# A four-layer graph network on eight cores: two queues issue the first loads, idle matmuls fill the start, the node softmax runs on all partitions, and every engine's parts are reordered

### What does this kernel compute?

```python
def norm(x): m = mean(x, -1); return (x - m) / sqrt(var(x, -1) + 1e-5)
# x: (64, 128, 256), adj: (64, 128, 128), float32
# layer 0
Xw = x @ Wv + bv
e = leaky_relu(Xw @ aw[:d] (columns) + Xw @ aw[d:] (rows) + ab, 0.2)
T = adj * exp(e); T = T / (sum(T, -1) + 1e-12)
x = norm(x + relu(x @ Wk[0] + T @ x @ Wk[1] + T @ T @ x @ Wk[2] + sum(bk)))
# layer 1, 8 heads of 32
Xp = x @ Wp + bp; Xc = Xp @ C.T
x = norm(x + relu(tanh(adj * (Xc @ Xp.T)) @ Xp))
# layer 2: one weight per node
q, k = x @ Wqk.T; v = x @ W_v.T
w = softmax(sum((q @ k.T / 8) * adj, -1), over the nodes)
x = norm(x + w * v)
# layer 3: three graph convolutions
h = relu(adj @ x @ W1 + b1); h = relu(adj @ h @ W2 + b2); x = norm(x + adj @ h @ W3 + b3)
```

### What does the change do?

Five things. (1) ScalarE issues the three first weight loads (the two halves of the first weights, and Wv joined with the small vectors), SyncE the rest, in a new order; the second weights are loaded and split by halves. (2) `start` and `start_bias` move behind the second half of lane 0's first product, and two groups of three idle matmuls are added around them. (3) The node weights are spread by two transposes of broadcast columns, so that all 128 partitions hold every node's weight, the softmax is taken on all partitions, and the second turn (`c_wcol`) is gone. (4) The scale of the scores moves from a scaled identity into a VectorE instruction, so the scaled identity goes. (5) The lists of parts of TensorE, ScalarE and VectorE are reordered throughout.

```diff
-        WARM = 10
+        WARM = 10, 3, 3
 # SyncE's list
             for c in range(C):
                 sp.dma_start(l0.xa_t[:, c], xT[0][:, c]).then_inc(xt0_loaded[c], 16)
-                part = slice(W_Z + c * D, W_Z + (c + 1) * D)
-                sp.dma_start(w_raw[:, part], wraw[:, part]).then_inc(w0_loaded[c], 16)
-            sp.dma_start(vectors[:], cols).then_inc(vectors_loaded, 16)
-            sp.dma_start(wv_t[:], wvT).then_inc(wv_loaded, 16)
-            load_weights(1)
+            for c in range(C):
+                sp.dma_start(w_raw[:, W_Y2 + c * Y2W:W_Y2 + c * Y2W + D], wraw[:, W_Y2 + c * D:W_Y2 + (c + 1) * D])\
+                  .then_inc(chunk_loaded[1][c], 16)
             load_xt(l1)
+            load_weights(2)
+            load_adj(l0)
+            load_xt(l2)
...
 # TensorE
             def c_wt(t):
                 pe.wait_ge(wsum_ready, t.at(1))
-                pe.matmul(t.bank(0)[0:G, D:D + P], t.wsum[:], scaled[:], start=True, stop=True).then_inc(wt_mm, 1)
-
-            def c_wcol(t):
-                pe.wait_ge(wnorm_ready, t.at(1))
-                pe.matmul(t.bank(1)[:, D:D + G], t.wnorm, ident[0:G, 0:G], start=True, stop=True).then_inc(wcol_mm, 1)
+                for b in range(G):
+                    w_b = t.wsum[:, b:b + 1].broadcast_to([P, P])
+                    mm = pe.transpose(t.bank(b)[:, D:D + P], w_b, ident[:])
+                mm.then_inc(wt_mm, 1)
...
-            warm()
+            warm(WARM[0])
             has_weights(0, 0)
             a_xw1(l0, 0, [0])
             a_xw1(l0, 1, [0])
-            start()
-            start_bias()
+            warm(WARM[1])
             has_weights(0)
             a_xw1(l0, 0, [1])
             a_xw1(l0, 1, [1])
+            start()
+            start_bias()
+            warm(WARM[2])
+            has_consts()
             has_weights(1)
             a_y2(l0, 0)
             a_y2(l0, 1)
             a_y2(l1, 0)
...
 # ScalarE
+            def load_first():
+                for c in range(C):
+                    part = slice(W_Z + c * D, W_Z + (c + 1) * D)
+                    act.dma_start(w_raw[:, part], wraw[:, part]).then_inc(chunk_loaded[0][c], 16)
+                act.dma_start(wv_cols[:], wvT).then_inc(wv_loaded, 16)
...
                 act.wait_ge(wmin_ready, t.at(1))
-                act.activation(t.wexp, t.bank(0)[0:G, D:D + P], exp, bias=t.wmin[:], scale=-1.0,
-                               accum_out=t.wden[:]).then_inc(wexp_ready, 1)
+                for b in range(G):
+                    act.activation(t.wexp[:, b:b + 1], t.wsum[:, b:b + 1], exp, bias=t.wmin[:, b:b + 1], scale=-1.0)
+                for b in range(G):
+                    op = act.activation(t.exp_rows[:, b], t.bank(b)[:, D:D + P], exp, bias=t.wmin[:, b:b + 1], scale=-1.0,
+                                        accum_out=t.wden[:, b:b + 1])
+                op.then_inc(wexp_ready, 1)
...
+            load_first()
+            start()
             xa_hi(l0, [0])
+            split_weights(0, 0)
             xa_hi(l0, [1])
-            start()
-            split_weights(0, 0)
             split_weights(0, 1)
             split_weights(1, 0)
             split_weights(1, 1)
+            split_weights(1, 2)
+            xa_hi(l1)
             split_weights(2)
...
 # VectorE
-                dve.tensor_tensor(t.qak, t.qk[:, :, 0:E], t.ps[:, :, QKVW:QKVW + E], ALU.mult)\
-                   .then_inc(qak_ready, 1)
+                dve.scalar_tensor_tensor(t.qak, t.qk[:, :, 0:E], -E ** -0.5, t.ps[:, :, QKVW:QKVW + E],
+                                         ALU.mult, ALU.mult).then_inc(qak_ready, 1)
...
-                dve.tensor_reduce(t.wmin[:], t.bank(0)[0:G, D:D + P], AX_X, ALU.min).then_inc(wmin_ready, 1)
+                dve.tensor_reduce(t.wmin[:], t.ps[:, :, D:D + P], AX_X, ALU.min).then_inc(wmin_ready, 1)
...
-                    op = dve.scalar_tensor_tensor(t.yb[:, b, :], t.bank(b)[:, 0:D], t.bank(1)[:, D + b:D + b + 1],
+                    op = dve.scalar_tensor_tensor(t.yb[:, b, :], t.bank(b)[:, 0:D], t.wnorm[:, b:b + 1],
```

More of the change, by code:

```diff
@@ L129, in __init__ @@
         self.qak = z.take(G, E)
-        w = Carve(sb(f"softmax{n}", [G, 2 * P]))
-        self.wexp, self.wnorm = w.take(P), w.take(P)
+        self.exp_rows = z.take(G, P)
+        self.wexp = sb(f"wexp{n}", [P, G])
+        self.wnorm = sb(f"wnorm{n}", [P, G])
         self.wsum = sb(f"wsum{n}", [P, G])
-        self.wmin = sb(f"wmin{n}", [G, 1])
-        self.wden = sb(f"wden{n}", [G, 1])
-        self.wrec = sb(f"wrec{n}", [G, 1])
+        self.wmin = sb(f"wmin{n}", [P, G])
+        self.wden = sb(f"wden{n}", [P, G])
+        self.wrec = sb(f"wrec{n}", [P, G])
         self.rsum = sb(f"rsum{n}", [P, G])
@@ L169, in build @@
         w_lo = sb("w_lo", [P, W_END], F32R)
-        wv_t = sb("wv_t", [P, C, D])
-        vectors = sb("vectors", [P, COLS])
-        at = Carve(vectors)
+        wv_cols = sb("wv_cols", [P, C * D + COLS])
+        at = Carve(wv_cols)
+        wv_t = at.take(C, D)
         aw_c, bv_c, bp_c, b1_c, b2_c, ab_c = (at.take(*shape) for shape in COLUMNS)
@@ L191, in build @@
         wv_loaded = sem("wv_loaded")
-        vectors_loaded = sem("vectors_loaded")
         bias_zeroed = sem("bias_zeroed")
         bias_loaded = sem("bias_loaded")
-        w0_loaded = [sem(f"w0_chunk{c}_loaded") for c in range(C)]
-        w_loaded = [None] + [sem(f"w{n}_loaded") for n in range(1, 8)]
+        chunk_loaded = [[sem(f"w{n}_chunk{c}_loaded") for c in range(C)] for n in range(2)]
+        w_loaded = [None, None] + [sem(f"w{n}_loaded") for n in range(2, 8)]
         w_hi_ready = [sem(f"w{n}_hi_ready") for n in range(8)]
@@ L644, in c_out, with warm @@
                           skip_group_check=True).then_inc(o_mm, 1)
-            def warm():
+            def warm(times):
                 pe.wait_ge(consts, 3)
-                for _ in range(WARM):
+                for _ in range(times):
                     pe.matmul(l2.quarter(0, 0), ones[:], ones[:], start=True, stop=True)
             def start():
-                pe.wait_ge(vectors_loaded, 16)
                 pe.wait_ge(wv_loaded, 16)
@@ L697, in _ @@
             a_y2(l1, 0)
-            has_consts()
+            a_y2(l1, 1)
+            has_weights(2)
             a_si(l0)
-            a_y2(l1, 1)
             a_xw1(l1, 0)
-            has_weights(2)
+            a_si(l1)
             a_xw1(l1, 1)
-            a_si(l1)
-            a_rsum(l0)
             has_bias_rows()
             a_xw0(l0, 0)
+            a_rsum(l0)
+            a_xw0(l1, 0)
+            a_rsum(l1)
             a_rt(l0)
-            a_xw0(l1, 0)
-            a_xw0(l0, 1)
-            a_ty2(l0)
+            a_xw0(l1, 1)
+            a_rt(l1)
             a_y2(l2, 0)
-            a_rsum(l1)
             a_y2(l2, 1)
[L715 to L720, removed]
             a_y2(l3, 0)
             a_y2(l3, 1)
-            a_rsum(l2)
[L724 to L737, removed]
+            a_ty2(l0)
+            a_xw0(l0, 1)
+            a_si(l2)
+            a_xw1(l3, 0)
+            a_si(l3)
+            a_ty2(l1)
+            a_tz(l0)
+            a_rsum(l2)
+            a_xw1(l2, 0)
             a_xw1(l3, 1)
             a_rsum(l3)
+            a_rt(l2)
+            a_tz(l1)
+            a_xw0(l2, 0)
+            a_xw1(l2, 1)
+            a_ty2(l2)
+            a_rt(l3)
+            a_x1t(l0)
+            has_c()
+            a_xw0(l2, 1)
+            has_weights(3)
+            a_tz(l2)
+            a_ty2(l3)
+            a_xpt(l0)
+            a_xw0(l3, 0)
+            a_xw0(l3, 1)
+            a_x1t(l1)
+            a_tz(l3)
+            a_xct(l0)
             a_xp(l0)
-            a_xct(l0)
-            a_rt(l3)
             a_xpt(l1)
             a_scores(l0, 0)
+            a_x1t(l2)
             a_xp(l1)
-            a_ty2(l3)
             a_xct(l1)
-            a_xw0(l3, 0)
             a_scores(l0, 1)
-            a_x1t(l2)
-            a_xw0(l3, 1)
-            a_tz(l3)
             a_scores(l1, 0)
+            a_x1t(l3)
             a_xpt(l2)
@@ L760, in _ @@
             a_scores(l1, 1)
+            a_scores(l2, 0)
             a_xh(l0)
             a_xpt(l3)
-            a_scores(l2, 0)
+            a_scores(l2, 1)
             a_xht(l1, 0)
@@ L767, in _ @@
             a_xct(l3)
-            a_scores(l2, 1)
+            a_xh(l1)
             b_x2t(l0)
-            a_xh(l1)
-            a_scores(l3, 0)
-            has_weights(4)
             a_xht(l2, 0)
             a_xht(l2, 1)
+            has_weights(4)
+            a_scores(l3, 0)
+            a_xh(l2)
             b_qkv(l0, 0)
-            a_xh(l2)
+            has_weights(5)
             a_scores(l3, 1)
@@ L783, in _ @@
             a_xht(l3, 0)
+            a_xht(l3, 1)
             b_qkv(l1, 0)
-            c_wcol(l0)
-            a_xht(l3, 1)
+            a_xh(l3)
             b_qkv(l2, 0)
-            a_xh(l3)
             b_qkv(l1, 1)
@@ L791, in _ @@
             c_ak(l1)
+            c_ax(l0)
```

(207 more changed lines are left out.)

54 lines of the change are left out of this document (17 added, 37 removed).

### What does the profiler show before the change?

One profiled execution on the slowest core, in us unless ns is written; L12 is line 12 of the kernel. 1 busy time (PEld: TensorE's weight loads), 2 busy tenths in 40 slices (PEclk: granted clock), 3 DMA queues, 4 the chain that ended last, 5 costly groups with the idle time before them and its releaser, 6 DMA issues.

```text
span 123.3 us, 2458 instructions; the slowest of 8 cores (120.9 to 123.3 us)
## 1 busy us (share of the span) xinstructions
PE 114.1 (93%) x940; PEld 104.2 (84%) x940; DVE 83.0 (67%) x251; ACT 60.1 (49%) x125; POOL 17.8 (14%) x36
## 2 busy tenths in 40 slices
PE   6899999999999999999988989998999999999920
PEld 6888999999999988887967867986888999999800
DVE  0315623648691873879779997899887965297891
ACT  4404530614155772839685544126538294987300
POOL 7007000000220020020020220040031020121260
PEclk9999999999999999999999999999999999999999
DMA  3799899300000000000000000000000000002205
GB/s 84 174 242 308 267 240 252 114 0 0 3 5 0 0 3 5 0 0 0 5 0 0 0 5 0 0 0 0 8 0 0 0 0 5 0 4 81 85 0 170
DMA packets 5590, 6.35 MB, mean 52 GB/s; under 512 B 966, under 2 KB 4294, under 8 KB 5580
## 3 DMA queue, kind: packets, MB, share of 16 engines
q1 hardware_dynamic: 5580, 6.21, 17.5%
HBM read 5.16 MB, written 1.05 MB: 50 GB/s over the span
## 4 chain that ended last, share of the span: by engine, by line
PE 78%; DVE 11%; DMA 3%; ACT 2%; issue 1%; POOL 1%; SPq 1%; POOLq 1%; DVEq 0%
PE ps L365 12%; PE ps L366 10%; PE ps L367 10%; PE ps L395 6%; PE ps L530 4%; PE ps L602 3%; PE ps L597 3%; PE ps L598 3%; PE ps L488 3%; DVE space L1205 3%; PE ps L466 3%; DMA space<-in_xT 3%; PE ps L388 3%; PE ps L643 2%; DVE st L1101 2%; PE ps L506 2%
## 5 line engine op out<-in xcount | busy, mean ns | idle before, releaser
L1438 POOL TENSOR_TENSOR rs<-ve,neg_half 128x2 f32<-128x2 f32 (+1 forms) x20 | 13.3, 667 | 95.0 <-DVE ve L1117 95.0
L365 PE MATMUL ps<-w_hi,split 128*128 128x256 f32 (+2 forms) x64 | 22.5, 351 | 0.7 <-ACT w_hi L869 0.6
L366 PE MATMUL ps<-w_lo,split 128*128 128x256 f32 (+2 forms) x64 | 20.3, 318 | 0.0
L367 PE MATMUL ps<-w_hi,split 128*128 128x256 f32 (+2 forms) x64 | 20.2, 316 | 0.0
L874 ACT ACTIVATE space<-ps 128x512 f32<-128x512 f32 x20 | 11.8, 595 | 7.3 <-PE ps L540 3.7
L365 PEld LDWEIGHTS ps<-w_hi,split 128*128 128x128 f32 x64 | 13.6, 212 | 2.1 <-ACT w_hi L869 0.9
L1124 DVE TENSOR_SCALAR space<-space,mv,rs 128x256 f32<-128x256 f32 x32 | 11.9, 406 | 4.1 <-POOL rs L1438 3.9
L366 PEld LDWEIGHTS ps<-w_lo,split 128*128 128x128 f32 x64 | 13.7, 214 | 0.2
L367 PEld LDWEIGHTS ps<-w_hi,split 128*128 128x128 f32 x64 | 13.6, 212 | 0.0
L1101 DVE BATCH_NORM_STATS2 st<-space 128x6 f32<-128x256 f32 x32 | 12.3, 418 | 0.3
L1205 DVE TENSOR_TENSOR space<-ps,space 128x1024 f32<-128x1024 f32 x8 | 9.8, 1219 | 3.0 <-PE ps L530 3.0
(11 more groups left out here) (98 smaller groups left out, 237.8 us busy)
## 6 DMA issues: line engine op xcount, KB each, us to landing
w_raw<-in_wraw SPq DMA_DIRECT2D x6, 256.0 KB, 6.9
space<-in_x SPq DMA_DIRECT2D x4, 256.0 KB, 6.2
out<-space SPq DMA_DIRECT2D x8, 128.0 KB, 1.7
space<-in_xT SPq DMA_DIRECT2D x3, 256.0 KB, 6.7
space<-in_aT SPq DMA_DIRECT2D x4, 128.0 KB, 6.1
w_raw<-in_wraw SPq DMA_DIRECT2D x1, 384.0 KB, 6.7
space<-in_xT SPq DMA_DIRECT2D x2, 128.0 KB, 2.9
w_raw<-in_wraw SPq DMA_DIRECT2D x2, 128.0 KB, 3.6
```

Source lines behind the costliest of these rows:

```text
L365: pe.matmul(dst, left[1], right[0], start=start, stop=False, skip_group_check=True)
L366: pe.matmul(dst, left[0], right[1], start=False, stop=False, skip_group_check=True)
L367: return pe.matmul(dst, left[0], right[0], start=False, stop=stop, skip_group_check=True)
L1438: pool.tensor_tensor(t.rs[n][:, part], t.ve[n][:, part], neg_half[:, part], ALU.pow)\
```

### How long did it take before?

| | |
|---|---|
| three runs | 124.19, 124.9, 137.0 us; median 124.9 us |
| the profiled execution's own time | 125.1 us |
| its span, slowest core (core 0) | 123.3 us; the other cores 120.9 to 122.4 us |
| TensorE busy | 114.1 us (93% of the span), 940 matmuls |
| VectorE, ScalarE, GpSimd busy | 83.0, 60.1, 17.8 us |
| mean granted TensorE clock, by core | 0.998 on core 0, 0.967 to 0.981 on the others |
| first 3 us and last 7.3 us of core 0, TensorE busy | 1.79 us and 1.98 us |
| DMA share, 6 to 21 us of core 0 | 0.85 to 1.00 |

### Did it help?

Faster: a run takes 5.0% less time than it did.

The kernel after took 118.38 us (118.29 to 118.45, 4 runs) against 124.9 us before; the ratio is 0.9495, 95% interval 0.9454 to 0.9536. All times are medians that leave out slow executions, in which cores show a lower clock than otherwise, such as the one of 137.0 us before. The slowest core's span fell from 123.3 to 116.7 us, and the eight cores now lie within 0.7 us of each other instead of 2.4 us.

What follows compares the result with a forecast made beforehand. The prediction took TensorE, busy 93% of the span, to bound the kernel. It summed 124.9 - 2.5 (clock) - 0.5 (earlier loads) + 0.5 (idle matmuls) - 1.0 (layer 2) = 121.4 us, range 118.6 to 124.9 us.

Steps and rivals of the forecast that it cites:

- the start's sum: At the kernel's start: clock minus 2.5 us, earlier real work minus 0.5 us, added idle matmuls plus 0.5 us, together minus 2.5 us.
- TensorE bounds the kernel, so the time falls by what its list loses: Whole kernel: TensorE, busy 93% of the span, sets the time; other engines' new orders matter only where they open a gap.
- The new order itself I count as zero: Reordered lists of parts throughout the kernel: no gain or loss of their own, 0 us in the sum.
- The clock, minus 2.5 us: At the start: filled gaps and moved tiny products let most cores keep the upper level or lose it for less time.
- earlier loads, minus 0.5 us: At the start: first weights from a second queue, by a shorter path, let real work begin some 0.5 us sooner.
- idle matmuls, plus 0.5 us: At the start: six added ones cost 1.3 to 2.6 us, about 1.2 us of it in existing waits; plus 0.5 us.
- Layer 2, minus 1.0 us: Layer 2: two TensorE groups give way to transposes for four lanes, minus 1.4 us busy, some 1.0 us of issue time.
- The forecast's way to a slower kernel: One core loses the level, idle matmuls cost 2.6 us, layers 2 and 3 gain waits: 127.5 us; chance of slower 0.11.

### Why was the prediction right on the direction and on the start's sum, and wrong on the order?

The main cause of the measured 6.5 us (124.9 to 118.4 us) is the new order of the parts, the step that the forecast counted as zero. With the new start and the new softmax in the old order the kernel took 123.2 us, with the new order 118.4 us: 4.8 us, with the granted clock as high in one as in the other. Under the old start, too, the order is worth 3.7 us (124.6 to 120.9 us, a new order of the later loads included). The forecast of 121.4 us was 3.0 us too high, and the result lies just below its range of 118.6 to 124.9 us.

- "TensorE bounds the kernel, so the time falls by what its list loses": right, and shown. Swapping parts in two places of TensorE's list, which took away 0.8 to 1.0 us of waits at 12 to 18 us, shortened the kernel by 0.9 us.
- "The new order itself I count as zero": the step that failed. The forecast called TensorE "nearly without a gap from 10 to 116 us"; the trace before has 1.9 us of gaps from 60 to 96 us on core 4. The new order brings them to 0.9 us, though the new softmax alone raises them to 2.75 us. It takes away another 1.0 us of waits at 12 to 18 us on core 4, and 1.7 us on the slowest core, that exist only with the new start. And it lets the matmuls follow each other more closely, 2.1 us over core 4. That last part cannot be seen as idle time: the record shows TensorE busy when the next matmul starts later than the columns need.
- "The clock, minus 2.5 us; earlier loads, minus 0.5 us; idle matmuls, plus 0.5 us", together minus 2.5 us: right in size within the new order, where going back to the old start cost 1.9 us (by the ratios to the kernel before) to 2.5 us (by the medians, 118.4 to 120.9 us). Nearly all of it hangs on the six idle matmuls: without them, the rest unchanged, the kernel took 120.6 us. Their cost of 0.5 us is as forecast. The earlier start of real work is not: the first weight product starts at 5.97 us before and 5.83 us after, on average over the cores, 0.1 us sooner and not 0.5 (5.5 to 5.8 us in the other runs with the new start). In the old order the same start gave 0.5 us: a faster TensorE arrived too early at parts whose inputs ScalarE and VectorE had not made (1.2 us of new waits on core 4), and in seven of ten runs a core lost part of the level all the same; in the other three it gave 1.4 to 1.9 us.
- Without the added idle matmuls, in one execution, the core that fell to 0.50 ended at 118.9 us and the one that did not at 116.1 us. On the clock the trace agrees with the Trainium skill, "TensorE: Matmul & The Clock Gate", Part 1: the low level is the default, and activity releases it. After the full change the ten idle matmuls at the very start of core 1 take 0.43 us each and the three at 6.9 us 0.23 us each.
- "Layer 2, minus 1.0 us": too large in the old order, where the new softmax alone gave 0.4 us (ratio 0.9970, 0.9935 to 1.0004), and 0.2 us when added to the new start, comparing runs in which no core lost much of the level. The second turn did go, but ScalarE's share of one lane's softmax rose from 0.54 to 1.7 us, VectorE waits 0.6 us for it in each lane, and TensorE's idle time from 60 to 96 us went from 1.9 to 2.75 us. What it is worth inside the new order was not tried.
- The forecast's way to a slower kernel, that the new order opens waits, did not come in the full change but did in its halves. With the new order for layer 0 alone, followed by the old one, the kernel took 126.1 us (3.3 us of waits between 18 and 60 us); with the old order for layer 0 followed by the new one, 125.0 us (2.6 us of waits where they meet). The clock has a share in both: in the second, cores that kept the level ended 0.6 us sooner than in the old order throughout, and the kernel is slow because most cores lose it around the wait.

How the 4.8 us split over the stretches stays partly open, since each half of the order was run only against the other's seam. On core 4 the waits removed (1.0 us early, 1.9 us later, less 0.4 us added between 18 and 60 us) add to 2.5 us, and the early part is shown by a run of its own. That the closer spacing makes most of the rest (2.1 us) was read from the traces, not tried alone, and what brings the starts closer is not known.

### What carries over to other kernels?

Where one engine is busy 93% of the time and in-order lists tie the engines together, the order of parts is a term of the sum: read the waits of that engine by stretch, and where it is already full, look at the spacing of its starts for time that "busy" hides. An order fits the timing it was made for; after a gain that moves one engine ahead, or a longer softmax step, look for new waits and fit the lists again, and do not judge a new order by its half (126.1 and 125.0 us here, against 123.2 us with none of it and 118.4 us with all). A time set by the slowest of eight cores needs the clock level kept on every one of them, and a few idle matmuls over a known gap can be worth more than they cost (2.2 us won net, 0.5 us of cost on a core that did not need them).

### What did the runs show of the hardware?

- The granted clock of one record misled: core 0 before shows PEclk 1.00 from 12 to 15 us, while its matmuls of 258 columns start 0.21 us apart, the spacing of the lower level. The two rows, of the timeline and of the stretches:

```profile
12.93 0.42 PE L365 MATMUL ps<-w_hi,split 128*128 128x258 f32 x1
13.15 0.42 PE L366 MATMUL ps<-w_lo,split 128*128 128x258 f32 x1
```

```profile
12.00:15.00 3.00, 2.92 (x14) 2.88 (x14) 1.92 (x5) 1.58 (x3) 0.03 (x1) 1.00 0.92 271
```

  By the spacing core 0 was at the lower level until about 17 us. It has 25 weight products 0.21 us behind one another, the other cores 10 to 19, and the two fastest cores 10 and 14, which fits that core 0 was the slowest. The Trainium skill, "TensorE: Matmul & The Clock Gate", section "Seeing it yourself", warns that such clock events have been observed to be unreliable; this trace agrees.
- With the same 0.62 us of gap between 9 and 12 us, and 0.77 and 0.43 us in the 3 us before, one core lost the upper level and another kept it, in one execution of the kernel without the added idle matmuls. The size of the gaps alone does not decide it: core 2 of that execution had no gap at all from 6 to 9 us and lost it (0.67 and 0.76 from 9 to 15 us). Seven of the eight cores fell in it.
- A wait of 2.6 us at 48 to 60 us, in the middle of the kernel, cost core 4 the level for part of the stretch (0.86), and core 6 with the same wait nothing (1.00). Seven of the eight cores lost part of it there or nearby (0.92 to 0.96 from 18 to 60 us).
- On core 4 from 20 us on, in the old order and the new, the first weight product of 256 columns behind a transpose or a float32 product of 128 columns started its successor 0.19 to 0.22 us later, behind a float32 product of 256 columns 0.30 to 0.31 us, and behind a bias product, which is fp32r like itself, 0.11 to 0.12 us.
- All eight cores ran weight products of 256 columns 0.117 to 0.118 us apart between 20 and 36 us, before and after. The Trainium skill, "TensorE: Matmul & The Clock Gate", section "Seeing it yourself", tells of a current limit that brings a die with three busy cores to 1.95 GHz; by that clock, as an estimate, 256 columns would need 0.131 us. The traces of this kernel do not show it.
